# Five edits of order, issue and padding in a two-layer transformer kernel on eight cores

**Profiler page.** One profiled execution on the slowest core, in us unless ns is written; L12 is line 12 of the kernel. 1 busy time (PEld: TensorE's weight loads), 2 busy tenths in 40 slices (PEclk: granted clock), 3 DMA queues, 4 the chain that ended last, 5 costly groups with the idle time before them and its releaser, 6 DMA issues.

```text
span 2508.6 us, 36428 instructions; the slowest of 8 cores (2483.7 to 2508.6 us)
## 1 busy us (share of the span) xinstructions
PE 2234.7 (89%) x11832; PEld 1030.3 (41%) x11832; DVE 1217.1 (49%) x2104; ACT 953.5 (38%) x1772; POOL 758.4 (30%) x600
## 2 busy tenths in 40 slices
PE   4787888999999899899999997989899678999998
PEld 1333334444443344344444443434444333444443
DVE  5776115778765640022324234765777651423228
ACT  3666353565643674311010112534666431010122
POOL 4111332676573374401002005036623340000100
PEclk9989999999999899999999998989999689999999
DMA  9211511000016534354531403048332424231329
GB/s 176 72 59 35 101 30 34 1 1 1 1 34 165 135 79 85 64 71 56 83 36 19 62 1 57 20 113 208 76 91 83 99 74 64 33 45 21 59 37 332
DMA packets 194771, 176.59 MB, mean 70 GB/s; under 512 B 80188, under 2 KB 153244, under 8 KB 194332
## 3 DMA queue, kind: packets, MB, share of 16 engines
q0 software_dynamic: 84368, 70.40, 19.3%
q1 hardware_dynamic: 110220, 103.85, 14.2%
HBM read 193.05 MB, written 29.36 MB: 89 GB/s over the span
## 4 chain that ended last, share of the span: by engine, by line
PE 65%; DVE 14%; issue 7%; DMA 5%; ACT 5%; POOL 2%; DVEq 0%; SPq 0%; ACTq 0%; POOLq 0%
PE PS L1588 23%; PE PS L1607 11%; PE PS L1431 7%; PE PS L1034 4%; PE PS L1002 4%; PE PS L596 3%; PE PS L953 2%; PE PS L989 2%; DMA W1s<-w1ag 2%; PE PS L1709 2%; PE PS L958 1%; ACT PB L1096 1%; DVE RMX L1250 1%; DVE TR L1247 1%; PE PS L1394 1%
## 5 line engine op out<-in xcount | busy, mean ns | idle before, releaser
L1588 PE MATMUL PS<-NTF,W1s 128*128 128x512 bf16 x2816 | 620.1, 383 | 27.2 <-DMA W1s<-w1ag 22.1
L1646 DVE SCALAR_TENSOR_TENSOR PROD<-PS,b1a,GE 128x512 bf16<-128x512 f32 x176 | 131.9, 751 | 620.6 <-PE PS L1588 479.3
L1588 PEld LDWEIGHTS PS<-NTF,W1s 128*128 128x128 bf16 x2816 | 276.9, 99 | 366.1 <-issue 42.9
L1631 ACT ACTIVATE GE<-PS,b1g 128x512 bf16<-128x512 f32 x176 | 120.7, 688 | 690.1 <-PE PS L1588 690.1
L1145 DVE TENSOR_REDUCE NM<-PS 128x1 f32<-128x640 f32 (+4 forms) x256 | 178.9, 735 | 157.5 <-PE PS L958 155.8
L1087 ACT ACTIVATE PTG<-PS 128x640 bf16<-128x640 bf16 (+4 forms) x256 | 164.1, 641 | 222.2 <-PE PS L989 221.8
L1002 PE MATMUL PS<-QK 128*128 128x512 bf16 x1024 | 246.2, 386 | 0.9 <-ACT QK L655 0.9
L1431 PE MATMUL PS<-A,WH 128*128 128x512 bf16 x1024 | 229.2, 384 | 5.4 <-DVE TR L1212 2.7
L1096 ACT ACTIVATE PB<-PS,NM 128x640 bf16<-128x640 f32 (+4 forms) x256 | 183.7, 727 | 49.4 <-DVE NM L1145 48.5
L1673 DVE TENSOR_TENSOR R<-R,PS 128x512 f32<-128x512 f32 x192 | 131.4, 687 | 143.4 <-PE PS L1607 143.4
L1607 PE MATMUL PS<-W2a,PROD 128*128 128x512 bf16 x768 | 197.0, 379 | 2.9 <-DVE R L1673 2.6
(11 more groups left out here) (167 smaller groups left out, 3041.4 us busy)
## 6 DMA issues: line engine op xcount, KB each, us to landing
W1s<-w1ag POOLq DMA_DIRECT2D x44, 512.0 KB, 5.9
VGT<-vg_scr SPq DMA_DIRECT2D x32, 512.0 KB, 5.1
XT<-x SPq DMA_DIRECT2D x16, 512.0 KB, 3.8
WH<-whag POOLq DMA_DIRECT2D x16, 512.0 KB, 8.1
R<-x SPq DMA_DIRECT2D x16, 512.0 KB, 5.8
vg_scr<-VG POOLq DMA_DIRECT2D x16, 512.0 KB, 3.6
XR<-x SPq DMA_DIRECT2D x32, 256.0 KB, 6.2
s_scr<-SO SPq DMA_DIRECT2D x32, 256.0 KB, 4.4
```

The costliest lines, as they stand in the source:

```text
L1588: mm = pe.matmul(self.bank(b), self.W1[m % 3][:, k, side * 128:(side + 1) * 128], self.NTF[:, k, c * 512:(c + 1) * 512], start=(k == 0), s ...
L1631: act.activation(self.GE[:, i % 3, :], self.bank(2 * self.pair[l][i]), AF.Gelu, bias=self.b1g[:, KH * l + m:KH * l + m + 1]).then_inc(sem[ ...
L1646: dve.scalar_tensor_tensor(self.PROD[:, m - m0, c * 512:(c + 1) * 512], self.bank(2 * self.pair[l][i] + 1), self.b1a[:, KH * l + m:KH * l ...
```

**Timings so far.**

- time, median of 3: 2508.93 us (2506.99 to 2509.67)
- profiled execution: 2510.12 us, its span 2508.6 us (slowest core)
- cores' spans: 2483.7 to 2508.6 us
- granted clock of the cores: 0.950 to 0.958
- PE, DVE, ACT, POOL busy: 2234.7, 1217.1, 953.5, 758.4 us

**Task.**

```python
def _layernorm(x, axis=-1, eps=1e-5): ...
x = L0_attn_x                       # (8, 2048, 1024)
xn = _layernorm(x)
s = _L0_attn_ref(xn, ...)           # channel attention
g = _silu(_L0_ffn_ref(xn, ...))     # two layers, below
x = x + s * g

# _L0_attn_ref
normed = layernorm(x) * ln_g + ln_b
h = silu(normed @ W_hidden + b_hidden); v, gate = h[..., :2048], h[..., 2048:]
qk = silu(normed @ W_qk + b_qk)
q = qk * os_gamma[0] + os_beta[0]; k = qk * os_gamma[1] + os_beta[1]
sim = einsum('bid,biD->bdD', q, k) / seq_len
out = v * sum(softmax(sim), axis=-1)[:, None, :] * gate
return out @ W_out + b_out + x

# _L0_ffn_ref, each of DEPTH = 2 layers; 8 heads of 64, window 512, HID = 2730
h = shift_token(x)                  # upper half of the channels, one token later
q, k, v = split(h @ wqkv, 3)
q = l2norm(q) * qs; k = l2norm(k) * ksc
q, k = rotary_xpos(q, k)
o = local_attention(q, k, v)        # a window and the one before it, banded mask
x = x + o @ wo
h = layernorm(shift_token(x)) * lg + lb
a, g = split(h @ w1 + b1, 2)        # 2730 columns each
x = x + (a * gelu(g)) @ w2 + b2
```

**Modification.**

1. The transposition of q and k goes one iteration later, to two behind in layer 0 and three behind in layer 1, with QR in two buffers; the first rotation product (T1) is written straight into QR and summed in place.
2. W1 slices 3 to 5 are loaded ahead of the first group's W2 slices, in both layers (in layer 1 between the last additions of b2 on GpSimd).
3. The zero row that layer 1's first shifted tile needs is set by VectorE after the last products of the feed-forward's third group, ahead of that group's sums into R, instead of after them.
4. The last W1 slice holds its 42 columns of the first half at 0 and its 42 of the gate at 64, so one set of 8 products per unit replaces two; W2's last slice is read with 42 rows.
5. In the scores, both heads' products are issued in turn ahead of both heads' masks, after a wait for both exponentials of the step before.

```diff
+        if m < KH - 1:
+            w1ag[:, m, :, 128:256] = w1g[:, :, m * 128:(m + 1) * 128]
+        else:
+            w1ag[:, m, :, 64:64 + REST] = w1g[:, :, m * 128:m * 128 + REST]
...
     # pe_proj (layer 0)
-            if 1 <= t <= NT:
-                self.pe_qk_t(pe, 0, t - 1)
+            if 2 <= t <= NT + 1:
+                self.pe_qk_t(pe, 0, t - 2)
...
     # dve_qk_rot
-        t1 = self.T1[l][:].rearrange("p (a h d) -> p a h d", a=2, d=DH)
+        qr = self.QR[l][t % 2]
+        t1 = qr[:].rearrange("p (a h d) -> p a h d", a=2, d=DH)
+        if t >= 2:
+            dve.wait_ge(sem["qkt_tp"], T - 1)
...
-        if T >= 1:
-            dve.wait_ge(sem["qkt_tp"], T)
-        dve.tensor_tensor(self.QR[l][:], self.T1[l][:], self.T2[l][:], op=ALU.add
+        dve.tensor_tensor(qr[:], qr[:], self.T2[l][:], op=ALU.add
...
     # pe_scores
-        for u in range(2):
-            if J >= 1:
-                pe.wait_ge(sem["pexp"], 2 * (J - 1) + u + 1)
-            for lo, hi in pieces:
+        if J >= 1:
+            pe.wait_ge(sem["pexp"], 2 * J)
+        for lo, hi in pieces:
+            for u in range(2):
                 pe.matmul(self.PS[:, 2 * u + lo // 512, lo % 512:lo % 512 + hi - lo],
                           self.QT[u * 64:(u + 1) * 64, hp, iv:iv + 128],
                           self.KT[u * 64:(u + 1) * 64, hp, k0 + lo:k0 + hi],
                           start=True, stop=(w == 0 and lo < 512))
+        for u in range(2):
             for lo in ((512,) if w == 0 else (0, 512)):
                 mm = pe.matmul(self.PS[:, 2 * u + lo // 512, 0:128], self.ident[:],
                                self.mask[:, lo:lo + 128], start=False, stop=True)
...
     # pool_ffn
+        if l == 0:
+            for m in range(3, 6):
+                self.pool_w1(pool, 0, m)
         for gi, (m0, m1) in enumerate(GROUPS[l]):
             self.pool_w2(pool, l, gi)
-            for m in range(m0, m1):
+            for m in range(max(m0, 3), m1):
                 if m + 3 < KH:
                     self.pool_w1(pool, l, m + 3)
...
     # pe_w1_unit
+        if m == KH - 1:
+            pe.wait_ge(sem["prod"], 88 * l + old + 1)
+            for k in range(DT):
+                mm = pe.matmul(self.bank(2 * p + 1), self.W1[m % 3][:, k, 0:128],
+                               self.NTF[:, k, c * 512:(c + 1) * 512],
+                               start=(k == 0), stop=(k == DT - 1))
+            mm.then_inc(sem["a_mm"], 1)
+            return
...
     # pe_w2_group
-                    mm = pe.matmul(self.bank(6 + c), self.PROD[:, i, t * 128:(t + 1) * 128],
-                                   self.W2[i // 4][:, i % 4, c * 512:(c + 1) * 512],
+                    rows = REST if m == KH - 1 else 128
+                    mm = pe.matmul(self.bank(6 + c),
+                                   self.PROD[0:rows, i, t * 128:(t + 1) * 128],
+                                   self.W2[i // 4][0:rows, i % 4, c * 512:(c + 1) * 512],
...
     # dve_ffn, after the products of a group and ahead of its sums
+            if l == 0 and gi == 2:
+                dve.memset(self.XNH[1][0:1, 16 % 3, :], 0.0).then_inc(sem["xnh_zero"], 1)
...
     # pe_qkv1 (layer 1)
-            if t >= 2:
-                self.pe_qk_t(pe, 1, t - 2)
+            if t >= 3:
+                self.pe_qk_t(pe, 1, t - 3)
...
     # pool_norm1
-        for t in range(NT):
+        for t in range(12):
             self.pool_b2(pool, 1, t)
+        for m in range(3, 6):
+            self.pool_w1(pool, 1, m)
+            self.pool_b2(pool, 1, 9 + m)
+        self.pool_b2(pool, 1, 15)
```

More of the change, by code:

```diff
@@ L21 @@
 KH = HIDP // 128
+REST = HID - 128 * (KH - 1)
 GROUPS = (((0, 8), (8, 15), (15, 22)), ((0, 7), (7, 14), (14, 22)))
@@ L92, in prep_inputs @@
         w1ag[:, m, :, 0:128] = w1a[:, :, m * 128:(m + 1) * 128]
-        w1ag[:, m, :, 128:256] = w1g[:, :, m * 128:(m + 1) * 128]
+        if m < KH - 1:
+            w1ag[:, m, :, 128:256] = w1g[:, :, m * 128:(m + 1) * 128]
+        else:
+            w1ag[:, m, :, 64:64 + REST] = w1g[:, :, m * 128:m * 128 + REST]
     g["w1ag"] = w1ag
@@ L104, in prep_inputs @@
         a.reshape(2, n, 128).transpose(2, 0, 1).reshape(128, 2 * n))
+    b1g[:, HIDP - 64:HIDP - 64 + REST] = b1g[:, HIDP - 128:HIDP - 128 + REST]
     g["b1a_t"] = tcol(b1a, KH)
@@ L283, in place @@
         self.QN = [at("QN0", [128, D], BF16, 198), at("QN1", [128, D], BF16, 98)]
-        self.T1 = [at("T1a", [128, D], BF16, 200), at("T1b", [128, D], BF16, 100)]
         self.T2 = [at("T2a", [128, D], BF16, 202), at("T2b", [128, D], BF16, 102)]
-        self.QR = [at("QR0", [128, D], BF16, 204), at("QR1", [128, D], BF16, 104)]
+        self.QR = [[at("QR00", [128, D], BF16, 200), at("QR01", [128, D], BF16, 204)],
+                   [at("QR10", [128, D], BF16, 100), at("QR11", [128, D], BF16, 104)]]
         self.PTG = [at("PTG0", [128, 2 * 5120], BF16, 160), at("PTG1", [128, 2 * 5120], BF16, 160)]
@@ L566, in pe_qk_t @@
             mm = pe.transpose(self.bank_bf(5)[:, b * 128:(b + 1) * 128],
-                              self.QR[l][:, b * 128:(b + 1) * 128], self.ident[:])
+                              self.QR[l][t % 2][:, b * 128:(b + 1) * 128], self.ident[:])
         mm.then_inc(sem["qkt_tp"], 1)
@@ L810, in dve_proj @@
         self.dve_ln_a(dve, 0)
-        for t in range(-3, NT + 1):
+        for t in range(-3, NT + 2):
             if 0 <= t < NT:
@@ L821, in dve_proj @@
                 self.dve_ln_b(dve, t + 3)
-            if t >= 1:
-                self.dve_qk_ev(dve, 0, t - 1)
+            if t >= 2:
+                self.dve_qk_ev(dve, 0, t - 2)
             if 0 <= t < NT:
@@ L1629, in act_gelu @@
             act.wait_ge(sem["prod"], I - 2)
-        act.wait_ge(sem["gg_mm"], I + 1)
+        if m == KH - 1:
+            act.wait_ge(sem["a_mm"], I + 1)
+            act.activation(self.GE[0:REST, i % 3, :],
+                           self.PS[64:64 + REST, 2 * self.pair[l][i] + 1, :], AF.Gelu,
+                           bias=self.b1g[64:64 + REST, KH * l + m:KH * l + m + 1]
+                           ).then_inc(sem["gelu"], 1)
+            return
+        act.wait_ge(sem["gg_mm"], 84 * l + i + 1)
         act.activation(self.GE[:, i % 3, :], self.bank(2 * self.pair[l][i]), AF.Gelu,
@@ L1645, in dve_prod @@
         dve.wait_ge(sem["gelu"], I + 1)
[L1646 to L1649, removed]
+        rows = REST if m == KH - 1 else 128
+        dve.scalar_tensor_tensor(self.PROD[0:rows, m - m0, c * 512:(c + 1) * 512],
+                                 self.PS[0:rows, 2 * self.pair[l][i] + 1, :],
+                                 self.b1a[0:rows, KH * l + m:KH * l + m + 1],
+                                 self.GE[0:rows, i % 3, :], op0=ALU.add, op1=ALU.mult
                                  ).then_inc(sem["prod"], 1)
@@ L1688, in pe_qkv1 @@
         pe.wait_ge(sem["prod"], 88)
-        for t in range(NT + 2):
+        for t in range(NT + 3):
             if t < NT:
@@ L1738, in dve_qkv1 @@
         sem = self.sem
-        dve.memset(self.XNH[1][0:1, 16 % 3, :], 0.0).then_inc(sem["xnh_zero"], 1)
-        for t in range(NT + 1):
+        for t in range(NT + 2):
             if t < NT:
                 self.dve_qk_sq(dve, 1, t)
-            if t >= 1:
-                self.dve_qk_ev(dve, 1, t - 1)
+            if t >= 2:
+                self.dve_qk_ev(dve, 1, t - 2)
             if t < NT:
```

**Outcome.** New time over old: 0.9737, so faster.

| | before | after |
|---|---|---|
| median | 2508.59 us (2506.99 to 2509.67, 4 runs) | 2443.36 us (2438.05 to 2445.40, 4 runs) |
| ratio after / before | | 0.9737, 95% interval 0.972 to 0.9754 |
| profiled span (slowest core) | 2508.6 us | 2441.1 us |
| granted clock of the cores | 0.950 to 0.958 | 0.955 to 0.958 |

The change makes the kernel 65 us faster, 2.6%.

The account below looks back on a forecast made before the run. The prediction took the kernel as bound by TensorE (89% busy). Its terms of 32, 10, 8, 11, 14 and 28 us summed to 103 us, cut to 95 for new waits, giving 2414 us, range 2378 to 2452.

Parts of the forecast that it names:

- Late transposes, layer 0: First projection: without TensorE's wait for QR, VectorE's 2.42 us idle before QN goes in 13 or so tiles, 32 us.
- Late transposes, layer 1: Second projection: TensorE's wait for QR goes with the later transposition of q and k, saving 10 us.
- Zero row set earlier: Shifted tile's wait: of 14.3 us, one wait of 8.4 us follows the layer's last sums; 8 us go.
- W1 slices loaded ahead of W2: Layer 1's 13.2 us wait, where the W1 slice queues behind seven W2 loads: 11 us go; little in layer 0.
- Last W1 slice merged, last W2 slice with 42 rows: Feed-forward W1 products: 64 of 2816 products, which take 620.1 us in all, are not done, saving 14 us.
- Scores side by side: Attention scores, 128 steps: both heads' products together and four masks in one run save at most some 55 us, counted 28.
- The other side: Attention: waiting for both exponentials adds about 1 us in each of 128 steps, 128 against 75 us, giving 2560; slower 0.03.

**Why the prediction was right, and where it was wrong.**

The forecast was 2414 us, 95 us less, within 2378 to 2452; the time is 2443.36 us, 65 us less. Its six terms added up to 103 us, 38 more than the gain. Three of them came within about 2 us. The other three, all counted too high, make 35 of the 38 by the stages of the traces: the first projection (7 us), the last slice (10 us) and the scores (about 18 us). The prediction had taken off 8 us for new waits, without naming them.

The main cause of the gain is the later transposition of q and k in both projections. With the transposition as late as before and everything else kept (the second buffer too), the kernel gave back 36 of the 65 us, 29 to 43 with both intervals. The two projections were longer by 21.8 and 9.8 us, and TensorE's wait for the rotated q and k was back at 61.2 us.

The zero row and the order of the W1 loads were not put back in any run; what is said of them, and of the 7 us a layer from the merged slice, is read from the two traces.

- **Late transposes, layer 0: mechanism right, size a little high.** The prediction took VectorE's idle time ahead of the normalization in one tile, 2.42 us, as that of every tile, counted it for 13, and said 32 us. The stage is 24.6 us shorter. The idle time had changed from tile to tile (0.9 to 2.6 us in the third to the twelfth), so one tile was no average; the tile's time afterwards is 13.6 us. VectorE is then the limit, as forecast: its idle time ahead of the normalization is 0.22 us in most tiles, and TensorE now waits for it elsewhere.
- **Late transposes, layer 1: right.** 10 us said, 10.6 us in the trace for the whole stage, 9.8 us when the lateness alone was undone.
- **Zero row set earlier: nearly right.** 8 us said. TensorE's wait of 8.45 us for the first shifted tile of layer 1's projection is gone, but the tiles behind it now wait 4.9 us for theirs instead of 2.8, so 6 us are left of it.
- **W1 slices loaded ahead of W2: right.** 11 us said, 12.7 us gained up to the start of slice 3 in layer 1 on the slowest core, 9.5 by the median of the eight. The wait of 13.15 us is now 1.0 us, and with it went eight products behind it that took 3.31 us, at a granted clock of 0.56.
- **Last W1 slice merged, last W2 slice with 42 rows: the step that failed by leaving something out.** The prediction counted the products left out, 14 us, and took the last W2 slice with 42 rows as free. The W1 part did give 7 us a layer. But each 42-row product between 128-row ones costs 0.21 us more, 32 in a layer: the third W2 group of layer 0 took 55.3 us instead of 48.7, that of layer 1 72.7 instead of 69.4. With these products at 128 rows the two groups were back at 48.6 and 69.8 us. The edit's net is about 4 us.
- **Scores side by side: the step that failed in size.** The products did become as fast as the best case of the prediction, four in the time of two, 0.5 us less in a step. It counted 28 us for 128 steps, some of the saving being lost to waits. With the scores' order and waits put back alone, the kernel was 19 us slower by the timed ratios, with 9 to 28 us in the interval; of the stages only layer 1's attention was longer, by 8.8 us on the slowest cores and 10.3 by the median of the eight, and layer 0's by 1.6 us and by nothing. In layer 0, every fourth step VectorE spends 4.6 us on a row sum and a row maximum before it reaches the scores' maxima. TensorE arrives sooner, waits 1.8 us for both exponentials and 0.5 us more behind them, and then does eight products in 3.5 us instead of 1.9, at 1.2 GHz (granted clock 0.51). When the row maximum was cut from 2.29 to 0.69 us, the wait fell from 23.3 to 2.9 us, the stage from 428.6 to 397.5 us, and the side-by-side products were worth about 8 us in it (11.5 by the median of the cores).
- **The other side did not come.** The prediction's way to a slower kernel, 2560 us, was that waiting for both exponentials of the step before costs 1 us in each of 128 steps. With that joint wait but the old product order, layer 1's attention was about 9 us longer by the median of the cores and layer 0's the same; timed, that kernel equals the one without the joint wait (0.9813 and 0.9811 of the time before). So the wait costs about 0.14 us a step in layer 1, and it is still part of why the scores gave less than was counted: under the same joint wait, the side-by-side order alone made layer 1's attention 19 us shorter.

The Trainium skill, page "TensorEngine Tiling (Array Packing)", section "Key Properties", says that a change of tiling mode drains TensorE and that different tiles work in parallel. This case's traces agree with both: two pairs of 64-row products take 0.38 us where one pair did, and a 42-row product between 128-row ones costs 0.21 us extra. The extra fits such a drain, but no run here tells it from another cost of a product with few rows.

The 3.2 us that core 1 loses in the hidden stage are not shared by the cores: by the median of the eight cores the stage takes 290.0 us before and 290.4 after. Left open is how the score edit's gain splits in the timed runs between products and wait, as their intervals (0.003 of the time either way) are as wide as the part asked for; and whether the whole edit is worth the 19 us of those runs or the 10 of the stages, both of which the interval allows.

**What to carry to other kernels.**

When a consumer waits in order for a slow producer on another engine, one more iteration of lateness and a second buffer can be worth more than any saved product, because the wait also holds up what the consumer would issue next for everyone else. Before a product is made cheaper, look at what its engine will then wait for: here the saved time was paid back in a wait and in products at the lower clock, until the other engine's block in front of it was shortened. And cutting a product's rows from 128 to 42 without cutting its columns saved no time here and cost 0.21 us each time.

**What the runs showed that was not expected.**

- A product with 42 rows among products with 128 cost 0.21 us more than one with 128 rows, on 0.22 us of its own.
- Four 64-row score products of two heads, in turn, took as long as two of one head: 0.38 us to the masks.
- After waits of 1.8 and 0.5 us TensorE did eight 512-column products in 3.53 us, then eight in 1.89: from 2.4 to 1.2 GHz and back (granted clock 1.00 before the waits, 0.51, then 1.00).
- On VectorE a 128x512 product in bf16 took 2.2 us while GpSimd added a 128x1024 tile (2.14 us), and 0.41 us right after. The Trainium skill, page "SBUF — State Buffer", section "SBUF: two separate sides", says that VectorE and GpSimd share one pair of ports, which an instruction holds to its end, also a VectorE one with two inputs from SBUF against a GpSimd one that reads SBUF; the trace agrees. No run here took that addition away.
- Taking 1.6 us from one VectorE instruction in every fourth step of layer 0's attention gave 34.4 us with the side-by-side scores and 22.7 us with the old order by the median of the cores, over 15 rows: 2.3 and 1.5 us a row. With the old order this was so although TensorE was busy 22.4 of every 23.5 us.
